# Second attention: the next row's values are projected behind the out product, the last norm is made inside the FFN ahead of it, and six step tables are new

## The chip, the cores and the metric

The kernel runs on one core of a Trainium2 chip. The metric is device time in microseconds for one execution, and the median of several executions is compared. A core has five engines that each run their own instruction stream in order: PE (TensorE, matmuls into PSUM), DVE (VectorE), ACT (ScalarE), POOL (GpSimd) and SP (which here only issues DMAs). They wait for one another through semaphores.

## What is computed

Two transformer layers on an input of 4 batch rows x 1024 tokens x 256 features, all in f32. Layer 0 has a Mamba-2 mixer as attention, layer 1 a gated linear attention; both have a mixture-of-experts FFN in which every expert is computed for every token. The reference, cut to what matters:

```
mod = (silu(c) @ wmod)                       # six vectors per batch row: sa, ca, ga, sb, cb, gb
h = layernorm(x) * (1 + ca) + sa
x = x + ga * attn(h)                         # layer 0: Mamba-2, layer 1: linear attention
h = layernorm(x) * (1 + cb) + sb
x = x + gb * ffn(h)

# layer 1 attention, 16 heads of 16
q, k = rope(x @ Wq), rope(x @ Wk);  v = x @ Wv
b = clip(sigmoid(x @ Wg + bg), 0.8, 0.9995)
S = S * b + phi(k) (x) v;  z = z * b + phi(k)       # phi = elu + 1, a scan over the tokens
y = (phi(q) @ S) / (phi(q) . z + eps);  return y @ Wo + bo

# ffn, 8 experts of 128 to 512, a shared one, top 2 of 8
h = x @ down_w + down_b;  gate = softmax(top2(softmax(x @ router_w + router_b - cost)))
out = sum_k gate_k * expert_k(gelu(h)) + 0.1 * shared(gelu(h))
return out @ up_w + up_b + (gelu(x) @ core_w + core_b)
```

## The kernel before

**Blocks and stages.** The 1024 tokens are cut into 8 blocks of 128. A block passes four stages: first attention (`attn0`), first FFN (`ffn(0, ...)`), second attention (`attn1`), second FFN (`ffn(1, ...)`). The attentions carry a state from block to block and work batch row by batch row (r = 0 to 3); the FFNs take all 4 rows as 512 columns. The norm in front of each stage has the number g = 0 to 3 and is split over the engines: DVE makes the sums (`norm_sums`, L1020), the root (`norm_root`, L1036) and the normalized rows (`norm_rows`, L1042), PE turns them (L1421), and ACT scales them into `hT` (L751).

**How the order is made.** Each engine's program is written as Python generators, one for each stage, that `yield` after every step. `beside(attn, ffn, ahead)` (L411) interleaves two of them by a table: before each step of the attention so many steps of the FFN are written as the table says. All five engines walk the same tables, so a step of the FFN stands at the same place on each of them. An FFN has 56 steps (`FFN_SLOTS`, from `FFN_ORDER`): `down`, pairs of hidden tiles such as `(12, 13)`, four steps for each expert's output (one a batch row), `gates`, the three parts of the next stage's norm, `turn_next`, `core`, `turn` and `up`. HEAD is the first 17 (up to the shared expert's output), TAIL the other 39. Of a pair of hidden tiles PE makes two products of 512 columns (L1665) and ACT two Gelus (L890); an expert's output is L1689 on PE, weighted on DVE (L1320).

**The walk** (L420). Block 0's first attention runs beside the setup, block 1's beside the first FFN of block 0, and block 0's second attention beside the rest of the setup and the head of an FFN. Then six loop iterations follow: in each, `attn0(i + 1)` stands beside the rest of `ffn(0, i)` and the head of `ffn(1, i - 1)` (table AHEAD0, 23 entries), and `attn1(i)` beside the rest of that FFN and the head of the next (AHEAD1, 32 entries). After the loop the rest of `ffn(0, 7)` runs alone, then `attn1(7)` beside `ffn(1, 6)` (LAST_AHEAD1), then norm 3 of block 7 alone (`start_ffn(3, 7)`), then `ffn(1, 7)` alone.

**A row of the second attention** on PE has seven steps: turn q and k (L1573), scores (L1584), numerators and state (L1593, L1604, and L1610; within them q and k of the next row are projected, L1428 with `lin_w,hT` 128x512), turn the numerators (L1616), project the next row's values (`project_v`, L1428 with `lin_w,hT` 128x256; not in the last row), turn the result `ly` (L1624), and the out product (L1428 with `lin_w,ygq`). In the step of the numerators DVE first turns the next row's q and k by their angles (L1199 to L1204), then updates the state (`lst`, L1238), and then divides (`ly`, L1247). `project_v` waits for `lst_made`, the turning of `ly` for `ly_made`, the out product for `lyT_made` (ACT, L870). ACT copies the projected values out of PSUM (`values`, L845).

**A row of the first attention** has three steps on PE: the product with the carried state and the new state (L1507, then L1513, which waits for POOL's `th`, L649, and DVE's `sz`), the diagonal part and the out product of the row before (L1518, L1494, L1496), and the turning of the next row's inputs (L1475 to L1479 and L1428).

## Time and profile before

| what | value |
|---|---|
| median of 3 runs | 1847.53 us (1846.13 to 1847.68) |
| the profiled execution | 1844.69 us, of which the profile's span is 1842.9 us |
| PE busy | 1585.4 us, 86% |
| DVE busy | 1263.8 us, 69% |
| ACT busy | 735.8 us, 40% |
| POOL busy | 256.9 us, 14% |
| chain that ended last | PE 64%, DVE 20%, issue 9%, ACT 5% |
| mean granted TensorE clock | 0.942 of full |

Positions in the profile are microseconds from the span's start. One loop iteration takes 211.6 us; one runs from about 995 to 1207 and the next from there to about 1418. The last stretch with an attention runs from about 1675 to 1767, and the last FFN from about 1778 to the end. A group in a timeline is a set of like instructions merged, and its bracket says how long the engine had been idle before it and what ended that. The clock is a share of full speed: 1.00 is 2.4 GHz and 0.50 is 1.2 GHz.

### The profile page before, as it was taken

The numbers are of one execution on the slowest core, as the hardware profiler recorded it, in microseconds if no ns is written. First come the engines' busy times: TensorE is split into PE (matmuls) and PEld (weight loads), VectorE is DVE, ScalarE is ACT, GpSimd is POOL, SyncE is SP. The second block draws the span as 40 slices with busy tenths as digits, with TensorE's granted clock in tenths as the row PEclk, the third lists the DMA queues.
The fourth block names the chain that finished last, engine by engine and source line by source line (L and its number), as shares of the span: only waits on it lengthen the run. The fifth ranks groups of instructions, "written<-read, shape, count | busy, mean of one in ns | idle before, by whom it ended". The sixth has DMA issues, their size and how long they took to land.

```text
span 1842.9 us, 29422 instructions
## 1 busy us (share of the span) xinstructions
PE 1585.4 (86%) x10204; PEld 1117.0 (61%) x10204; DVE 1263.8 (69%) x3416; ACT 735.8 (40%) x1288; POOL 256.9 (14%) x358
## 2 busy tenths in 40 slices
PE   4777976898998889898898889988998989898968
PEld 3564654566666666556665666656665666665646
DVE  4795884588666976678665986669666786655642
ACT  0314421463444434363343634453343634435432
POOL 2150230013100230013100230003200131000000
PEclk8797987999999999999999999999999999999989
DMA  5131120012110111012110111002101111000010
GB/s 235 32 113 24 55 52 12 1 33 64 35 35 14 55 41 35 24 33 63 35 35 14 38 46 46 24 16 63 50 15 36 27 58 35 24 24 12 1 35 12
DMA packets 70273, 73.87 MB, mean 40 GB/s; under 512 B 4821, under 2 KB 63207, under 8 KB 69354
## 3 DMA queue, kind: packets, MB, share of 16 engines
q1 hardware_dynamic: 66666, 59.28, 10.0%
q0 software_dynamic: 3456, 12.58, 3.6%
q8 instruction: 94, 1.54, 0.3%
q14 instruction: 57, 0.47, 0.1%
HBM read 54.01 MB, written 5.26 MB: 32 GB/s over the span
## 4 chain that ended last, share of the span: by engine, by line
PE 64%; DVE 20%; issue 9%; ACT 5%; POOL 1%; DMA 0%; SPq 0%; DVEq 0%; POOLq 0%; ACTq 0%
PE F L1665 13%; PE F L1689 13%; PE A L1428 10%; DVE area_s L1110 3%; PE F L1708 3%; PE A L1496 2%; PE A L1584 2%; PE A L1593 2%; PE F L1428 2%; PE A L1604 2%; PE A L1513 2%; PE A L1518 2%; PE F L1692 2%; PE F L1721 1%; DVE area_s L1089 1%
## 5 line engine op out<-in xcount | busy, mean ns | idle before, releaser
L1689 PEld LDWEIGHTS F<-ffn_w,u_ring 128*128 128x128 f32 x2688 | 332.0, 192 | 79.5 <-issue 58.4
L1689 PE MATMUL F<-ffn_w,u_ring 128*128 128x128 f32 x2688 | 354.6, 278 | 12.2 <-issue 6.8
L1665 PE MATMUL F<-gl,ffn_w 128*128 128x512 f32 x672 | 340.5, 633 | 25.3 <-issue 13.5
L890 ACT ACTIVATE u_ring<-F,ffn_c 128x512 f32<-128x512 f32 x336 | 225.5, 689 | 239.0 <-PE F L1665 237.1
L1665 PEld LDWEIGHTS F<-gl,ffn_w 128*128 128x128 f32 x672 | 122.6, 201 | 154.7 <-issue 94.3
L1320 DVE SCALAR_TENSOR_TENSOR fo<-F,gates,fo 128x128 f32<-128x128 f32 x448 | 125.8, 344 | 108.4 <-PE F L1689 105.1
L1428 PE MATMUL A<-hT,w_in 128*128 128x128 f32 (+1 forms) x704 | 155.0, 370 | 0.0
L709 POOL DMA_DIRECT2D x<-x x24 | 21.0, 874 | 846.0 <-DVE x L1054 653.0
L1428 PEld LDWEIGHTS A<-hT,w_in 128*128 128x128 f32 x704 | 98.7, 198 | 40.9 <-issue 40.7
L1428 PE MATMUL A<-lin_w,hT 128*128 128x512 f32 (+1 forms) x256 | 100.0, 519 | 25.9 <-DVE lst L1238 21.8
L1110 DVE TENSOR_TENSOR_SCAN area_s<-area_v,ident 128x256 f32<-128x256 f32 x96 | 94.4, 1043 | 0.0
L1428 PEld LDWEIGHTS A<-lin_w,hT 128*128 128x128 f32 x256 | 46.1, 197 | 60.5 <-issue 28.0
L861 ACT ACTIVATE tz<-A 128x512 f32<-128x512 f32 x32 | 19.1, 597 | 143.3 <-PE A L1604 143.3
L1496 PE MATMUL A<-w_out,xs 128*128 128x256 f32 x256 | 73.7, 438 | 0.0
L1199 DVE TENSOR_TENSOR xs<-A,rope 128x512 f32<-128x512 f32 x32 | 22.1, 692 | 73.4 <-PE A L1428 72.7
L751 ACT ACTIVATE hT<-A,mod_c 128x128 f32<-128x128 f32 x128 | 46.5, 470 | 62.5 <-PE A L1421 62.5
L1230 DVE TENSOR_TENSOR area_v<-A,upto 128x512 f32<-128x512 f32 x64 | 41.2, 686 | 29.5 <-PE A L1584 29.4
L751 ACT ACTIVATE hT<-F,mod_c 128x128 f32<-128x128 f32 x128 | 46.5, 472 | 32.9 <-PE F L1421 32.9
L1089 DVE SCALAR_TENSOR_TENSOR area_s<-area_v,mam_c,area_s 128x512 f32<-128x512 f32 x64 | 48.0, 750 | 15.9 <-ACT area_s L785 14.8
L1496 PEld LDWEIGHTS A<-w_out,xs 128*128 128x128 f32 x256 | 53.8, 221 | 7.6
L1708 PE MATMUL F<-ffn_w,gh 128*128 128x256 f32 x256 | 58.0, 380 | 0.3 <-ACT hT L751 0.3
L1221 DVE TENSOR_TENSOR xs<-xs,parity 128x256 f32<-128x256 f32 x64 | 24.3, 422 | 41.8 <-ACT xs L857 41.8
(247 smaller groups left out, 2786.6 us busy)
## 6 DMA issues: line engine op xcount, KB each, us to landing
area_v<-decays SPq DMA_DIRECT2D x24, 512.0 KB, 3.7
x<-x POOLq DMA_DIRECT2D x24, 512.0 KB, 4.6
x<-gate_bias SPq DMA_DIRECT2D x21, 512.0 KB, 3.6
eb<-decays SPq DMA_DIRECT2D x64, 128.0 KB, 3.1
ffn_w<-in_ffn_w SPq DMA_DIRECT2D x2, 3232.0 KB, 17.1
x<-in_x SPq DMA_DIRECT2D x8, 512.0 KB, 3.7
ygq<-decays SPq DMA_DIRECT2D x8, 512.0 KB, 4.1
out<-x SPq DMA_DIRECT2D x8, 512.0 KB, 2.9
```

What stands on the lines that cost most here:

```text
L751: last = act.activation(hT[s][:, k, r * P:(r + 1) * P], bank[k][:, r * P:(r + 1) * P], ACT.Identity, scale=mod_c[g][:, 1, k, r:r + 1], bia ...
L890: act.activation(u[j % RING][:, :], F[j % 2][:, :], ACT.Gelu, bias=ffn_c[y][:, col:col + 1]).then_inc(u_made[y].sem, 1)
L1089: c.step(dve, blk, dve.scalar_tensor_tensor(o, src[:, :, k:k + P], w[k], o, ALU.mult, ALU.add))
L1110: last = dve.tensor_tensor_scan(seg[:, q:q + 2 * P], src[:, q:q + 2 * P], ident2[:, :], 0.0, ALU.mult, ALU.add)
L1230: dve.tensor_tensor(v3(am[k], 4), v3_(A[k][:, :], 4), bc(upto[:, :].unsqueeze(1), P, 4, P), ALU.mult).then_inc(am_made.sem, 1)
L1320: last = dve.scalar_tensor_tensor(fo[:, w], src[:, w], gates[:, r, e:e + 1], fo[:, w], ALU.mult, ALU.add)
L1428: last = pe.matmul(dst, lhs(k), rhs(k), start=(k == 0), stop=(k == KD - 1))
L1496: last = pe.matmul(bank[:, 0:D], yg_of[r][:, m, :], w_out[:, m, :], start=(m == 0), stop=(m == 3))
L1513: pe.matmul(A[1][:, :], bt[:, :], xdec, start=True, stop=True).then_inc(dst_raw.sem, 1)
L1665: pe.matmul(F[j % 2][:, :], w[:, c0:c0 + P], gl[:, :], start=True, stop=True).then_inc(hid_raw[y].sem, 1)
L1689: last = pe.matmul(F[2 + n % 2][:, t], u[j % RING][:, t], w[:, c0:c0 + L], start=(j == js[0]), stop=(j == js[-1] and not shared))
L1708: pe.matmul(o, ghT[:, k, t], w[:, W_CORE + k * D:W_CORE + (k + 1) * D], start=(r % 2 == 0 and k == 0), stop=False, skip_group_check=True)
```

## The change

Three things are edited. In the second attention `project_v(r + 1)` moves out of a step of its own into the step of the out product, behind it, on PE and (as `values`) on ACT, so that a row has six steps. In the last part of the walk norm 3 of block 7 is made within `ffn(1, 6)`, at that FFN's own norm steps, and no longer between the two FFNs. And the six tables are new: AHEAD1 and LAST_AHEAD1 since a row has fewer steps, the others in some entries.

```diff
-            beside(attn1(NBLK - 1), ffn(1, NBLK - 2, None), LAST_AHEAD1)
-            start_ffn(3, NBLK - 1)
+            beside(attn1(NBLK - 1), ffn(1, NBLK - 2, (3, NBLK - 1)), LAST_AHEAD1)
             alone(ffn(1, NBLK - 1, None))
...
(ACT, second attention)
                     yield
+                    act.wait_ge(*ly_turned(blk, r))
+                    act.activation(lyT[:, :], A[3][:, D:2 * D], ACT.Copy).then_inc(lyT_made.sem, 1)
+                    yield
                     if r < B - 1:
                         values(r + 1)
-                        yield
-                    act.wait_ge(*ly_turned(blk, r))
-                    act.activation(lyT[:, :], A[3][:, D:2 * D], ACT.Copy).then_inc(lyT_made.sem, 1)
-                    yield
                     yield
...
(PE, second attention)
                     last.then_inc(num_turned.sem, 1)
                     yield
-                    if r < B - 1:
-                        project_v(r + 1)
-                        yield
                     pe.wait_ge(*ly_made(blk, r))
...
                     over_d(A[3][:, 0:D], lambda k: lyT[:, k * P:(k + 1) * P], lambda k: wo[:, k, :]
                            ).then_inc(out2_raw.sem, 1)
+                    if r < B - 1:
+                        project_v(r + 1)
                     yield
...
-LAST_AHEAD1 = [1, 3, 5, 8, 2,
+LAST_AHEAD1 = [3, 1, 5, 8, 2,
```

DVE loses one empty `yield` a row. `norm_sums` of norm 3 needs the residual of the last row of `attn1(7)` and is step 29 of the FFN, so the new LAST_AHEAD1 places only the 28 steps ahead of it beside the attention: 3, 1, 5, 8, 2 in front of the first row, 4, 1, 1, 1, 2 within row 0, and zero from there on. The other 28 steps follow the attention. AHEAD1 still places all 56.

What this moves on PE, at three places. The first is the last stretch, from the end of the numerators of row 1 of `attn1(7)` on. (`A` and `F` are PSUM banks, `lin_w,hT` 128x256 the values' projection, `ygq` holds `ly`, `u_ring` and `gl` belong to the FFN.) Before:

```order
L1616 MATMUL A<-ident,tz 128x128 x4
L1689 MATMUL F<-ffn_w,u_ring 128x128 x4
L1428 MATMUL A<-lin_w,hT 128x256 x2
L1624 MATMUL A<-ident,ygq 128x128 x2
L1689 MATMUL F<-ffn_w,u_ring 128x128 x4
L1428 MATMUL A<-lin_w,ygq 128x256 x2
L1689 MATMUL F<-ffn_w,u_ring 128x128 x4
L1573 MATMUL A<-ident,xs 128x128 x4
L1665 MATMUL F<-gl,ffn_w 128x512 x3
```

After:

```order
L1613 MATMUL A<-ident,tz 128x128 x4
L1618 MATMUL A<-ident,ygq 128x128 x2
L1425 MATMUL A<-lin_w,ygq 128x256 x2
L1425 MATMUL A<-lin_w,hT 128x256 x2
L1570 MATMUL A<-ident,xs 128x128 x4
L1581 MATMUL A<-xs 128x256 x8
L1590 MATMUL A<-xs,lst 64x128 x8
```

The FFN's products have left this row and the rows behind it. The second place is the last row of the second attention in the loop, from the state products (L1610) to the branch back. Before:

```order
L1610 MATMUL A<-v,xs 128x136 x2
L1689 MATMUL F<-ffn_w,u_ring 128x128
L1692 MATMUL F<-cw,gatesT 128x128
L1689 MATMUL F<-ffn_w,u_ring 128x128
L1692 MATMUL F<-cw,gatesT 128x128
L1616 MATMUL A<-ident,tz 128x128 x4
L1624 MATMUL A<-ident,ygq 128x128 x2
L1428 MATMUL A<-lin_w,ygq 128x256 x2
L430 REGISTER_ALU
L430 COMPARE_AND_BRANCH
```

After:

```order
L1607 MATMUL A<-v,xs 128x136 x2
L1685 MATMUL F<-ffn_w,u_ring 128x128
L1688 MATMUL F<-cw,gatesT 128x128
L1613 MATMUL A<-ident,tz 128x128 x4
L1618 MATMUL A<-ident,ygq 128x128 x2
L1685 MATMUL F<-ffn_w,u_ring 128x128
L1688 MATMUL F<-cw,gatesT 128x128
L1685 MATMUL F<-ffn_w,u_ring 128x128
L1688 MATMUL F<-cw,gatesT 128x128
L1425 MATMUL A<-lin_w,ygq 128x256 x2
L430 REGISTER_ALU
L430 COMPARE_AND_BRANCH
```

Two of the four steps of the shared expert now stand between the turning of `ly` and the out product. The third place is rows 1 and 2 of the first attention in the loop, from the row's inputs on (L1428 with `w_in` is their last part; L1708 is the FFN's `core`, L1714 its `turn`, L1721 its `up`, L1642 to L1649 the next FFN's `down`). Before:

```order
L1428 MATMUL A<-hT,w_in 128x128 x8
L1689 MATMUL F<-ffn_w,u_ring 128x128 x3
L1708 MATMUL F<-ffn_w,gh 128x256 x8
L111 REGISTER_ALU
L1507 MATMUL A<-xs,state 128x128 x4
L1513 MATMUL A<-th,bt 128x512
L1712 REGISTER_ALU
L1714 MATMUL F<-ident,fo 128x128 x4
L1721 MATMUL F<-ffn_w,gl 128x256 x4
L1642 MATMUL F<-hT,ffn_w 32x128 x8
L1428 MATMUL F<-hT,ffn_w 128x512 x2
L1649 MATMUL F<-ident,u_ring 128x128
```

After:

```order
L1425 MATMUL A<-hT,w_in 128x128 x8
L111 REGISTER_ALU
L1504 MATMUL A<-xs,state 128x128 x4
L1510 MATMUL A<-th,bt 128x512
L1685 MATMUL F<-ffn_w,u_ring 128x128 x3
L1704 MATMUL F<-ffn_w,gh 128x256 x8
L1708 REGISTER_ALU
L1710 MATMUL F<-ident,fo 128x128 x4
L1515 MATMUL A<-area_s,th 64x128 x8
```

The state products now stand directly behind the row's inputs, and `core` has gone behind them; `up` and `down` come after the diagonal part (L1515, before L1518) and the out product of row 0.

## Rows read from the trace of the kernel before

**Rows 1.** Busy time by stretch: one loop iteration.

```profile
core 0: us, PE busy (x) PEld busy (x) DVE busy (x) ACT busy (x) POOL busy (x), PEclk, DMA share, GB/s
852.70:1064.40 211.70, 189.86 (x1250) 133.50 (x1250) 153.25 (x417) 91.07 (x160) 30.03 (x39) 0.97 0.13 37
```

**Rows 2.** PE timeline, last stretch: start, length, group, [idle before <-releaser].

```profile
1717.87 0.60 PE L1573 MATMUL A<-ident,xs 128*128 128x128 f32 x4
...
1765.93 1.13 PE L1428 MATMUL A<-lin_w,ygq 128*128 128x256 f32 x4 [0.47 <-ACT ygq L870]
1772.93 1.97 PE L1421 MATMUL F<-ident,u_ring 128*128 128x128 f32 x8 [5.87 <-DVE u_ring L1046]
1777.90 1.08 PE L1642 MATMUL F<-hT,ffn_w 128*32 128x128 f32 x16 [3.00 <-ACT hT L751]
1778.91 3.12 PE L1428 MATMUL F<-hT,ffn_w 128*128 128x512 f32 x4
```

**Rows 3.** PE timeline, second attention of block 0.

```profile
313.85 1.06 PE L1573 MATMUL A<-ident,xs 128*128 128x128 f32 x4
...
333.32 0.60 PE L1573 MATMUL A<-ident,xs 128*128 128x128 f32 x4
...
346.34 1.13 PE L1428 MATMUL A<-lin_w,hT 128*128 128x256 f32 x4 [1.73 <-DVE lst L1238]
...
352.04 0.60 PE L1573 MATMUL A<-ident,xs 128*128 128x128 f32 x4
```

**Rows 4.** Busy PE and its granted clock in one 3 us piece, same stage.

```profile
318.00:321.00 3.00, 2.13 (x24) 0.50 0.00 0
```

**Rows 5.** PE timeline, first FFN of block 7, alone.

```profile
1641.84 1.88 PE L1665 MATMUL F<-gl,ffn_w 128*128 128x512 f32 x4
...
1667.00 0.64 PE L1642 MATMUL F<-hT,ffn_w 128*32 128x128 f32 x16
```

**Rows 6.** PE timeline, second attention of one loop iteration.

```profile
1149.48 1.13 PE L1428 MATMUL A<-lin_w,hT 128*128 128x256 f32 x4 [1.29 <-DVE lst L1238]
...
1173.57 1.13 PE L1428 MATMUL A<-lin_w,ygq 128*128 128x256 f32 x4 [1.08 <-ACT ygq L870]
...
1187.81 1.13 PE L1428 MATMUL A<-lin_w,hT 128*128 128x256 f32 x4 [1.74 <-DVE lst L1238]
1188.78 0.38 PE L1624 MATMUL A<-ident,ygq 128*128 128x128 f32 x2
...
1201.65 0.38 PE L1689 MATMUL F<-ffn_w,u_ring 128*128 128x128 f32 x2
...
1203.21 0.66 PE L1616 MATMUL A<-ident,tz 128*128 128x128 f32 x4
1204.88 0.44 PE L1624 MATMUL A<-ident,ygq 128*128 128x128 f32 x2 [1.01 <-DVE ygq L1247]
1205.79 1.13 PE L1428 MATMUL A<-lin_w,ygq 128*128 128x256 f32 x4 [0.47 <-ACT ygq L870]
1209.38 2.92 PE L1665 MATMUL F<-gl,ffn_w 128*128 128x512 f32 x3 [2.46 <-issue]
```

**Rows 7.** DVE timeline, batch row 2 of that attention.

```profile
1188.16 0.42 DVE L1247 TENSOR_TENSOR ygq<-A,lden 128x256 f32<-128x256 f32 x1
```

**Rows 8.** PE timeline, first attention of the next iteration.

```profile
1268.66 0.83 PE L1689 MATMUL F<-ffn_w,u_ring 128*128 128x128 f32 x6
...
1275.82 1.99 PE L1721 MATMUL F<-ffn_w,gl 128*128 128x256 f32 x8 [0.69 <-ACT gl L906]
...
1288.55 1.13 PE L1507 MATMUL A<-xs,state 128*128 128x128 f32 x8 [0.69 <-DVE x L1137]
1290.27 1.10 PE L1513 MATMUL A<-th,bt 128*128 128x512 f32 x2 [0.59 <-POOL th L649]
...
1306.60 0.89 PE L1671 MATMUL F<-ident,gates 128*9 128x128 f32 x4 [3.39 <-DVE gates L1302]
```

**Rows 9.** POOL timeline, same place.

```profile
1271.32 1.04 POOL L649 TENSOR_TENSOR th<-th,dec_last 128x512 f32<-128x512 f32 x1 [1.43 <-DVE th L1119]
```

More of the change, by code:

```diff
@@ L865, in attn1 @@
                     yield
-                    if r < B - 1:
-                        values(r + 1)
-                        yield
                     act.wait_ge(*ly_turned(blk, r))
@@ L871, in attn1 @@
                     yield
+                    if r < B - 1:
+                        values(r + 1)
                     yield
@@ L1618, in attn1 @@
                     yield
-                    if r < B - 1:
-                        project_v(r + 1)
-                        yield
                     pe.wait_ge(*ly_made(blk, r))
@@ L1629, in attn1 @@
                            ).then_inc(out2_raw.sem, 1)
+                    if r < B - 1:
+                        project_v(r + 1)
                     yield
@@ L1778 @@
 ALL, HEAD, TAIL = range(len(FFN_SLOTS)), range(17), range(17, len(FFN_SLOTS))
-AHEAD0 = [5, 4, 5, 0, 0,
-          5, 1, 0, 7, 0, 6, 2,
-          0, 0, 2, 3, 0, 1, 1,
+AHEAD0 = [5, 3, 5, 1, 0,
+          5, 1, 3, 4, 0, 6, 2,
+          0, 0, 0, 3, 2, 1, 1,
           4, 6, 0, 4,
           ]
-AHEAD1 = [1, 7, 9, 2, 0,
-          4, 3, 3, 0, 1, 1, 1,
-          3, 2, 1, 0, 2, 0, 0,
-          1, 1, 1, 0, 0, 0, 2,
-          1, 3, 5, 2, 0, 0]
-FIRST_AHEAD0 = [1, 1, 7, 4, 4,
-                1, 2, 0, 3, 0, 3, 5,
-                3, 1, 5, 1, 0, 5, 4,
-                3, 1, 1, 1,
-                ]
-LAST_AHEAD1 = [1, 3, 5, 8, 2,
-               4, 1, 0, 1, 7, 2, 0,
-               0, 2, 1, 1, 1, 0, 1,
-               2, 3, 4, 0, 3, 0, 0,
-               1, 2, 1, 0, 0, 0]
-SETUP_SLOTS = [7, 2]
-SETUP_AHEAD0 = [0, 0, 1, 0, 0, 1, 0, 0, 1, 0, 0, 1, 0, 0, 1, 0, 0, 1, 0, 0, 1, 0, 0]
+AHEAD1 = [3, 5, 9, 2, 0,
+          4, 3, 3, 0, 2, 1, 3,
+          2, 1, 0, 2, 0, 1, 1,
+          1, 0, 0, 2, 1, 4, 3,
+          1, 0, 2]
+FIRST_AHEAD0 = [0, 3, 6, 4, 4,
+                1, 0, 3, 2, 0, 3, 4,
+                4, 1, 5, 2, 0, 4, 6,
+                1, 1, 1, 1,
+                ]
+LAST_AHEAD1 = [3, 1, 5, 8, 2,
+               4, 1, 1, 1, 2, 0, 0,
+               0, 0, 0, 0, 0, 0, 0,
+               0, 0, 0, 0, 0, 0, 0,
+               0, 0, 0]
+SETUP_SLOTS = [7, 2]
+SETUP_AHEAD0 = [0, 0, 1, 0, 0,
+                1, 0, 0, 1, 0, 0, 1,
+                0, 0, 1, 0, 0, 1, 0,
+                0, 1, 0, 0,
+                ]
 SETUP_AHEAD1 = [0, 0, 1, 0, 0,
-                1, 0, 0, 0, 1, 0, 0,
-                0, 0, 0, 0, 0, 0, 1,
-                0, 0, 0, 0, 0, 0, 1,
-                1, 4, 2, 4, 2, 2]
+                1, 0, 1, 0, 0, 1, 0,
+                1, 1, 0, 0, 1, 0, 1,
+                0, 0, 0, 0, 0, 4, 2,
+                2, 2, 2]
 NSMALL = 10
```

## The prediction, made before the changed kernel had run

> **What bounds the kernel now.** I read the views in this order. The busy time by stretch gives the loop: 189.86 of 211.70 us of PE are busy at a mean clock of 0.97 [rows 1]. So PE is the bound and it has about 22 us of holes in an iteration; DVE is busy 153 us. A change of order can only fill holes of PE, open new ones, or change the clock. Then the PE timeline of three places shows which wait ends each hole. In the last stretch nothing covers norm 3 of block 7: the out product of the last row starts at 1765.93 and the next FFN at 1777.90, with waits of 5.87 and 3.00 us for DVE's and ACT's parts of the norm [rows 2]. In the second attention of the loop the values' projection waits 1.29 and 1.74 us for DVE's state update [rows 6]. In the first attention the gates are waited for 3.39 us, and that wait ends with DVE [rows 8].
>
> **Part 1, the last stretch: what goes.** From the start of row 1 of `attn1(7)` at 1717.87 to the FFN at 1777.90 are 60.0 us, and the FFN's first groups then run at the lower clock: 1.08 against 0.64 us, and 3.12 against 1.88 us for a group of the same shape [rows 2, 5], 1.6 us more. Together 61.6 us, in which the attention's rows 1 to 3, 22 FFN steps and the bare norm lie.
>
> **What comes.** Rows 1 to 3 have no FFN beside them, since the table ends after 28 steps. The stage of block 0 shows nearly bare rows. Row 1 takes 333.32 - 313.85 = 19.5 us; in it lies one `down` of about 2.5 us (0.64 + 1.88), which covered the 0.9 us between `ly`'s turning and the out product (1205.79 - 1204.88) [rows 3, 5, 6]. Bare it is 19.5 - 2.5 + 0.9 = 17.9 us. Row 2 takes 352.04 - 333.32 = 18.7 us with two pairs of hidden tiles of 1.88, bare 18.7 - 3.8 + 0.9 = 15.8. The new order of the values adds to each: their projection takes 1188.78 - 1187.81 = 0.97 us and lay inside the wait for `ly`, which DVE had ready at 1188.58 [rows 6, 7]. So `ly` is turned 0.2 us sooner, the projection follows the out product at its full length, and a row is 0.8 us longer: 18.7 and 16.6, together 35.3. Row 3 projects nothing for a next row: the mean 17.6 less 1.0 for values, 1.9 for q and k, and about 1.5 (an estimate) for what DVE does to them before `lst` gives 13.2. The bare rows make 48.5 us. Behind them come the 28 steps left. They run alone for `ffn(0, 7)` with a norm inside, from 1641.84 to 1667.00 [rows 5]: 25.2 us, and the norm's chain fits, since there too it starts shortly after an attention's last residual. Six of these steps (2.8 us) used to stand ahead of row 1; row 0 without them waits about 0.9 us for `ly`, so row 1 starts 1.9 us sooner. Sum: 48.5 + 25.2 - 1.9 = 71.8 against 61.6, **+10.2 us, taken as +10**.
>
> **Its bounds.** At full clock the slow pieces go: 15 + 15 + 11 = 41 us, so +3. If each row runs like row 1 (18.7, 18.7, 14.6) and the FFN then starts at the lower clock as the loop does (three products in 2.92 us, where four take 1.88 [rows 5, 6], some 2.7 us until it is over), it is +16.
>
> **A rule against the middle of this.** In the nearly bare rows a piece of 3 us had 2.13 us busy at a clock of 0.50 [rows 4], the level of 1.2 GHz, while other pieces there were at 2.4. The Trainium skill, TensorE: Matmul & The Clock Gate, section What's actually happening, says that the throttled clock is the default and that activity releases it. By it, rows without the FFN would stay at 1.2 GHz and this part would be at its upper bound of +16, not +10; the rows show both levels. That case is a rival below.
>
> **Part 2, the second attention in the loop.** The number of products is the same; only holes move. Row 0: the wait of 1.29 us becomes one for `ly`, 0.6 longer, and parts of it come back at the out product: +0.3. In row 1 `down` is ahead and ACT's work for it holds `lyT`: 1.08 us of wait remain although the projection lay in front [rows 6]. Without it the out product starts 0.2 sooner and the projection comes after: +0.65. Row 2: 1.74 us of wait become about 2.7, `ly` is 0.2 sooner and 0.97 comes later: +0.65 with what is lost in between. Together +1.6. In row 3 two shared steps go behind `ly`'s turning; two such steps take 1203.21 - 1201.65 = 1.6 us [rows 6], so `ly` is turned 1.6 us sooner, and the wait of 0.47 is covered. From `ly`'s turning to the next iteration's first product are 1209.38 - 1204.88 = 4.5 us, of which 2.46 are the loop's branch. If the branch is reached once `lyT` is there, with the queued shared steps still running, the 4.5 stay and this part is +1.6 - 1.6 = 0. If it starts only after the last product, 1.1 us more. I take 0, since the last semaphore in front of the branch is `lyT`'s. ACT's `values` wait for a product that comes later, and q's turned copy is queued behind them on ACT; 0.4 us, hidden, since PE turns q after the projection anyway.
>
> **Part 3, the first attention in the loop.** Row 1's inputs end at 1268.66. Before, 4 us of FFN stood there. Now the product with the old state (about 0.9 us) comes at once and L1513 behind it waits for POOL's `th`, which ends at 1271.32 + 1.04 = 1272.36 [rows 9], after DVE's part: a new hole of 2.8 us. Queued behind it are the expert's last output, `core` and the diagonal part. The wait of 0.69 in front of `up` goes [rows 8], as the diagonal part now stands there: row 2's inputs come 2.1 us later. Behind them the waits of 0.69 and 0.59 [rows 8] vanish and a short one for DVE's residual appears: row 2's diagonal part comes 1.1 us later. DVE works on from there without a longer wait to the gates, for which PE waits 3.39 us. So **+1.1 us**. Bounds: -2.3, if DVE gains all of what the diagonal part of row 1 is sooner (it comes at about 1278 and not at 1280.3), and +2.1. The steps moved beside the convolution (three outputs one product sooner) and those around norm 0 find PE busy before and after: 0.
>
> The loop has six iterations: 6 x (0 + 1.1) = **+6.6**, bounds -14 and +19.
>
> **Part 4, the start.** In block 0's second attention two pairs of hidden tiles (2 x 1.88) go from a busy row 3 into row 1's waits, one of which already covered 0.9; three rows pay 0.8 each for the values: -3.8 + 0.9 + 2.4 = -0.5. With the tail's smaller moves **-1**, bounds -4 and +3. FIRST_AHEAD0 moves a few outputs between rows that have no wait: 0. SETUP_AHEAD0 is the same numbers.
>
> **Sum.** 10 + 6.6 - 1 = +15.6, on the profiled execution's 1844.69: 1860.3. The median of the runs is 2.84 above that execution, so the forecast is 1863 us. (The span is 1842.9; 1.8 us lie around it.)
>
> **Rivals.**
> 1. *The bare rows at the lower clock.* For it: [rows 4] and the skill's rule. Against: other pieces of the same rows at full clock. +16 in the last stretch: 1847.5 + 16 + 6.6 - 1 = 1869 us. Chance 0.13.
> 2. *The norm is worth more than the bare rows.* The rows run at the lower bound, +3, and the loop's new hole is absorbed in DVE's slack (part 3 near 0): 1847.5 + 3 + 0 - 1 = 1849.5, no change that can be told. For it: the bare norm is the largest hole of the page's end. Chance 0.14.
> 3. *The loop pays, faster.* Place: the diagonal part of row 1, 2.3 us sooner. DVE starts its scans for row 2 sooner, its 3.39 us wait at the gates shrinks by all of that, and the decision falls where DVE, not PE, sets the gates: from about 1.7 us an iteration gained it outweighs the last stretch. 6 x -2.3 = -14, last stretch at +5, start -1: 1837.5 us. Against: row 2's inputs are later on PE, and DVE needs them. Chance 0.15.
> 4. *The change doesn't do what it says*: the norm inside the FFN stalls PE anyway, because DVE weighs an expert first. It costs no more than the norm's chain behind the attention, 5.87 us on top: 1868 us. Chance 0.06.
>
> **How the numbers follow.** My own case has 0.52, 1863 us, between 1853 and 1869. The range reaches to the cases on both sides until 0.1 is left out at either end: 1840 to 1874. A difference of 0.2% (3.7 us) is about what a measurement of this kernel can tell from no change. Faster by more: rival 3 and the edge of 2, 0.16. Within: the rest of rival 2, 0.14. Slower: my case, 1 and 4, 0.70.
>
> **What the next profile would show.** Right: no wait of 5.87 us for norm 3 in front of the last FFN; in place of it rows 1 to 3 of `attn1(7)` of 16 to 19 us with PE half idle, then 25 us of FFN without an attention. In the loop a wait of about 2.8 us at L1510 (before L1513) for POOL in row 1, and the gates' wait still there. Iterations of 212 to 214 us. Wrong: an iteration under 210 us, or bare rows of 14 us or less. What would make the forecast wrong most is the loop, since each microsecond there counts six times, and the clock, whose falls behind a hole cost 1 to 3 us each and can vanish or appear with a small shift.

## The result and the profile after

| | median us | runs | ratio to before (95% interval) |
|---|---|---|---|
| before | 1846.83 | 4, 1841.41 to 1847.68 | |
| changed | 1863.47 | 4, 1859.71 to 1869.11 | 1.0105 (1.0072 to 1.0138) |

The forecast of 1863 us is met and the change is slower: by 19.4 us by the ratio, by 16.6 us between the two medians. The sum behind the number is right in some terms only. The profiled execution of the changed kernel took 1869.11 us with a span of 1867.4, the slowest of its four, 24.5 above the span of before.

The page's first part, for the changed kernel:

```profile
span 1867.4 us, 29419 instructions
...
PE 1596.3 (85%) x10204; PEld 1127.0 (60%) x10204; DVE 1265.0 (68%) x3416; ACT 731.0 (39%) x1282; POOL 253.9 (14%) x358
```

PE is busy 10.9 us longer with the same number of products, at a mean granted clock of 0.939 where before had 0.942: time at the lower clock. Two loop iterations of the changed kernel by stretch, to be held against [rows 1] (columns as there):

```profile
704.34:916.63 212.29, 189.97 (x1250) 133.57 (x1249) 153.08 (x418) 91.39 (x160) 29.50 (x39) 0.97 0.13 37
916.63:1133.66 217.03, 192.91 (x1250) 135.42 (x1249) 153.32 (x418) 91.40 (x160) 29.51 (x39) 0.95 0.13 36
```

The same code takes 212.3 us in one iteration and 217.0 in the next, at a mean clock of 0.97 and 0.95. In before the five full iterations were 211.2 to 211.8 us. To place the 24.5 us I cut both traces at the gates' product of each second attention (L1544, in the changed kernel L1541): up to the first of these the changed kernel is 0.9 us sooner, over the six pieces from there 14.1 us later (1290.0 against 1275.9), over the seventh piece, which holds the loop's last second attention and then `ffn(0, 7)` alone, 3.9 (136.1 against 132.2), and from there to the last output 7.4 (163.0 against 155.6). Below, an iteration means the stretch from one L1544 to the next, and a position in it is counted from there.

Cut where the loop begins and ends, the traces can be held against the sum's own terms. The loop's first product starts at 365.88 us where before has 367.65, the first product behind the loop at 1646.86 and 1630.00. So the part ahead of the loop is 1.8 us shorter (forecast -1), the loop 18.6 us longer, 3.1 an iteration (forecast +6.6, 1.1 an iteration), and what follows 7.6 us longer (forecast +10).

**The last stretch**, PE timeline of the changed kernel, answers to [rows 2]:

```profile
1732.72 0.60 PE L1570 MATMUL A<-ident,xs 128*128 128x128 f32 x4
1734.84 1.15 PE L1581 MATMUL A<-xs 32*128 32x256 f32 x16 [1.53 <-DVE xs L1219]
1736.86 1.97 PE L1590 MATMUL A<-xs,lst 128*64 128x128 f32 x16 [0.87 <-DVE area_v L1228]
...
1746.47 0.44 PE L1618 MATMUL A<-ident,ygq 128*128 128x128 f32 x2 [2.56 <-DVE ygq L1245]
...
1750.66 0.60 PE L1570 MATMUL A<-ident,xs 128*128 128x128 f32 x4
...
1767.25 0.69 PE L1570 MATMUL A<-ident,xs 128*128 128x128 f32 x4
...
1780.28 1.88 PE L1661 MATMUL F<-gl,ffn_w 128*128 128x512 f32 x4
...
1798.67 1.56 PE L1704 MATMUL F<-ffn_w,gh 128*128 128x256 f32 x6 [0.32 <-ACT hT L750]
...
1805.44 0.64 PE L1638 MATMUL F<-hT,ffn_w 128*32 128x128 f32 x16
1806.02 1.98 PE L1425 MATMUL F<-hT,ffn_w 128*128 128x512 f32 x4
```

The bare rows take 17.9, 16.6 and 13.0 us, and each has waits for DVE and ACT (in row 1 they are 1.53, 0.87, 2.56 and 0.47). The norm costs PE 0.32 us where it cost 5.87 and 3.00. The last FFN starts at full clock (0.64 and 1.98 against 1.08 and 3.12).

**Row 3 of the second attention and the branch**, PE timeline of the changed kernel, the ends of two iterations, answers to [rows 6]:

```profile
786.44 0.44 PE L1618 MATMUL A<-ident,ygq 128*128 128x128 f32 x2 [1.01 <-DVE ygq L1245]
...
788.58 2.08 PE L1425 MATMUL A<-lin_w,ygq 128*128 128x256 f32 x4
791.18 5.58 PE L1661 MATMUL F<-gl,ffn_w 128*128 128x512 f32 x8 [0.52 <-issue]
...
1433.73 3.88 PE L1661 MATMUL F<-gl,ffn_w 128*128 128x512 f32 x8 [1.61 <-issue]
```

From `ly`'s turning to the first product behind the branch are 4.7 us, and the branch's wait shrank to 0.52. Over the trace's five iterations this distance is 4.6 to 5.3 us, in before 4.5 to 5.0: the products queued behind `lyT` don't add to it. The eight products behind the branch take 5.58 us here and 3.88 in another iteration.

**Row 2 of it**, PE and its clock in pieces behind the wait of 2.56 us for `ly` (at 981.75, 1198.79 and 1413.85), three iterations:

```profile
982.00:985.00 3.00, 3.00 (x12) 2.37 (x11) 2.75 (x21) 0.38 (x1) 0.00 (x0) 0.56 0.05 8
1199.00:1202.00 3.00, 2.97 (x19) 2.58 (x18) 2.75 (x21) 0.66 (x2) 0.00 (x0) 1.00 0.05 8
1412.70:1417.00 4.30, 3.12 (x18) 2.73 (x19) 4.02 (x24) 0.70 (x3) 0.00 (x0) 1.00 0.04 6
```

The same wait is followed by a fall of the clock in one of these iterations and by none in the two others. In the iteration with the fall row 3 starts at 69.6 us of the iteration, in the others at 68.1; in before it was 66.4. Of the loop's six second attentions three have row 3 at 69.5 to 69.7 us and three at 68.1.

**Row 1 of the first attention**, PE and POOL timelines of the changed kernel, answer to [rows 8] and [rows 9]; the last three lines are the same place one iteration later:

```profile
849.69 1.06 PE L1504 MATMUL A<-xs,state 128*128 128x128 f32 x8
853.54 1.10 PE L1510 MATMUL A<-th,bt 128*128 128x512 f32 x2 [2.80 <-POOL th L648]
854.48 0.83 PE L1685 MATMUL F<-ffn_w,u_ring 128*128 128x128 f32 x6
855.14 3.62 PE L1704 MATMUL F<-ffn_w,gh 128*128 128x256 f32 x16
...
889.01 0.60 PE L1667 MATMUL F<-ident,gates 128*9 128x128 f32 x4 [3.40 <-DVE gates L1299]
...
1067.22 1.59 PE L1510 MATMUL A<-th,bt 128*128 128x512 f32 x2 [2.80 <-POOL th L648]
1068.60 1.49 PE L1685 MATMUL F<-ffn_w,u_ring 128*128 128x128 f32 x6
1069.88 4.23 PE L1704 MATMUL F<-ffn_w,gh 128*128 128x256 f32 x16
```

```profile
852.35 1.04 POOL L648 TENSOR_TENSOR th<-th,dec_last 128x512 f32<-128x512 f32 x1 [1.43 <-DVE th L1117]
```

The new hole is there with its 2.80 us in all six iterations, and the gates' wait of 3.40 too. In the second of the two iterations the three groups behind the hole take 7.31 us, in the first 5.55. The granted clock in the 3 us behind the hole is 1.00 in two of the six iterations and 0.50 to 0.58 in four.

### The profile page after: what moved, and what is told of

Its sections match the earlier page's. It is cut to its first block, busy times and chain, and to the rows that moved or that the text cites. A ratio compares the mean times of both kernels' runs of the same rounds, so it can differ in the third digit from the quotient of the medians.

```text
span 1867.4 us, 29419 instructions
## 1 busy us (share of the span) xinstructions
PE 1596.3 (85%) x10204; PEld 1127.0 (60%) x10204; DVE 1265.0 (68%) x3416; ACT 731.0 (39%) x1282; POOL 253.9 (14%) x358
## 4 chain that ended last, share of the span: by engine, by line
PE 62%; DVE 20%; issue 10%; ACT 5%; POOL 2%; DMA 0%; DVEq 0%; SPq 0%; POOLq 0%; ACTq 0%
PE F L1661 13%; PE F L1685 12%; PE A L1425 10%; DVE area_s L1108 3%; PE F L1704 3%; PE A L1493 2%; PE A L1590 2%; PE A L1581 2%; PE A L1601 2%; PE F L1688 2%; PE A L1510 1%; PE A L1515 1%; DVE area_s L1087 1%; PE F L1425 1%; PE A L1504 1%
## 5 line engine op out<-in xcount | busy, mean ns | idle before, releaser
L1661 PE MATMUL F<-gl,ffn_w 128*128 128x512 f32 x672 | 336.2, 626 | 22.3 <-issue 8.2
L1425 PEld LDWEIGHTS A<-hT,w_in 128*128 128x128 f32 x704 | 98.7, 199 | 37.6 <-issue 37.4
L1425 PEld LDWEIGHTS A<-lin_w,hT 128*128 128x128 f32 x256 | 51.2, 210 | 36.0 <-issue 25.7
L1510 PE MATMUL A<-th,bt 128*128 128x512 f32 x64 | 41.6, 738 | 20.0 <-POOL th L648 20.0
L750 ACT ACTIVATE hT<-F,mod_c 128x128 f32<-128x128 f32 x128 | 46.5, 472 | 29.3 <-PE F L1418 29.3
```

The source lines that it names most:

```text
L750: last = act.activation(hT[s][:, k, r * P:(r + 1) * P], bank[k][:, r * P:(r + 1) * P], ACT.Identity, scale=mod_c[g][:, 1, k, r:r + 1], bia ...
L1425: last = pe.matmul(dst, lhs(k), rhs(k), start=(k == 0), stop=(k == KD - 1))
L1510: pe.matmul(A[1][:, :], bt[:, :], xdec, start=True, stop=True).then_inc(dst_raw.sem, 1)
L1661: pe.matmul(F[j % 2][:, :], w[:, c0:c0 + P], gl[:, :], start=True, stop=True).then_inc(hid_raw[y].sem, 1)
```

## The experiments

My theory was the prediction's sum: a last part of +10, the loop at +1.1 an iteration from the new hole, the second attention at zero. The rival that the trace brought up is that the clock falls behind some holes, and that this costs more than the holes. Each run was compared with executions of before measured beside it; a difference in us is the ratio less one, times their median.

**1. Parts undone, or alone.** Part 1 undone in the changed kernel (old lines, old table with the values' entry added to the next):

```diff
-            beside(attn1(NBLK - 1), ffn(1, NBLK - 2, (3, NBLK - 1)), LAST_AHEAD1)
+            beside(attn1(NBLK - 1), ffn(1, NBLK - 2, None), LAST_AHEAD1)
+            start_ffn(3, NBLK - 1)
```

> The changed kernel with its last part undone: norm 3 of block 7 alone between the two FFNs, and all 56 FFN steps beside the last attention (old table, fitted to six steps a row). Theory (the bare rows cost more than the norm that they replace): the last stretch is 7.6 us shorter, as the two traces differ there (24.5 us in the span less 16.9 at the start of the first FFN of block 7), so about 1856 us where the changed kernel has 1863.5; the trace shows rows 1 to 3 with the FFN beside them and the wait of 5.9 us for the norm again. Rival (the norm inside the FFN is worth as much, and what was lost there came from the clock in this one trace): the same or slower than the changed kernel, 1863 to 1866 us.

Measured: 1858.65 us, ratio 1.0068 (1.0050 to 1.0087). The changed kernel is at 1.0105, so part 1 is worth about 0.0037, 6.8 us, though the two intervals overlap. Its profile has five iterations of 211.6 to 212.3 us, with the same 2.80 us hole in them, and in none of the six does the clock fall behind it:

```profile
1069.56 1.10 PE L1511 MATMUL A<-th,bt 128*128 128x512 f32 x2 [2.80 <-POOL th L649]
1070.49 0.83 PE L1686 MATMUL F<-ffn_w,u_ring 128*128 128x128 f32 x6
1071.16 3.62 PE L1705 MATMUL F<-ffn_w,gh 128*128 128x256 f32 x16
```

So the two traces differ in the loop too, by 12.1 us (1268.9 against 1281.0), though the code there is the same. Behind the loop, where part 1 lies, they differ by 6.3 us (206.8 against 213.1).

The old AHEAD0 in the changed kernel:

```diff
-AHEAD0 = [5, 3, 5, 1, 0,
-          5, 1, 3, 4, 0, 6, 2,
-          0, 0, 0, 3, 2, 1, 1,
+AHEAD0 = [5, 4, 5, 0, 0,
+          5, 1, 0, 7, 0, 6, 2,
+          0, 0, 2, 3, 0, 1, 1,
```

> The changed kernel with the old table of the first attention (AHEAD0 of before), all else as changed. Theory of the prediction (the hole of 2.80 us for POOL's th costs 1.1 us an iteration): 6 x 1.1 = 7 us less than the changed kernel, 1857 us. Theory by the new trace (the hole also brings PE to the lower clock in the FFN's pieces behind it, 1.5 to 2 us more in four of five iterations: from the turning of row 0's inputs to the gates' turning 52.0 to 52.3 us where before had 49.2): 6 x 3 = 18 us less, about 1846 us, with iterations of 209 to 211.5 us. Rival (the lower clock comes and goes with the branch and not with this hole): within 3 us of the changed kernel, iterations still 212 to 217 us, although the hole at L1510 is gone.

Measured: 1855.90 us, ratio 1.0050 (1.0037 to 1.0063). The whole table AHEAD0 is worth 0.0055, 10 us: between the two theories, 7 and 18 us. With the old table the iterations are 211.6 to 212.1 us.

Part 1 alone in before:

```diff
-            beside(attn1(NBLK - 1), ffn(1, NBLK - 2, None), LAST_AHEAD1)
-            start_ffn(3, NBLK - 1)
+            beside(attn1(NBLK - 1), ffn(1, NBLK - 2, (3, NBLK - 1)), LAST_AHEAD1)
...
-LAST_AHEAD1 = [1, 3, 5, 8, 2,
-               4, 1, 0, 1, 7, 2, 0,
+LAST_AHEAD1 = [3, 1, 5, 8, 2,
+               4, 1, 1, 1, 0, 2, 0,
...
```

> The kernel before with only the last part of the change: norm 3 inside the FFN, 28 FFN steps placed as the changed kernel has them, the other 28 behind the attention. Values stay in their own step. Theory: rows 1 to 3 bare cost 47.6 us less 3 x 0.8 for the values, the rest as in the changed kernel: 6 to 9 us slower than before, 1853 to 1856 us. Rival (the norm is worth more than the bare rows, and the loop made the loss): within 3 us of before or faster.

Measured: 1849.06 us, ratio 1.0018 (1.0007 to 1.0029), +3.3 us: below the theory, and near my lower bound of +3. In its trace the part behind the loop is 4.1 us longer than in before (209.6 against 205.5). Busy time by stretch, rows 1 to 3 and the 28 steps behind them:

```profile
1715.82:1731.54 15.72, 10.99 (x92) 7.25 (x90) 9.50 (x21) 2.48 (x5) 0.00 (x0) 0.89 0.01 1
1731.54:1747.11 15.57, 10.90 (x92) 6.94 (x90) 9.50 (x21) 2.59 (x5) 0.00 (x0) 0.89 0.00 1
1747.11:1760.50 13.39, 8.98 (x85) 6.07 (x84) 6.93 (x18) 2.86 (x4) 0.00 (x0) 0.88 0.01 2
1760.50:1785.03 24.53, 23.53 (x133) 17.46 (x131) 10.99 (x47) 9.68 (x18) 0.00 (x0) 1.00 0.00 1
```

With the values in their own step the bare rows 1 and 2 take 15.7 and 15.6 us; behind the out product, in the changed kernel, 17.9 and 16.6.

**2. The 28 steps spread over the rows**, in the changed kernel and then, with three more ahead of row 0, in before:

```diff
-LAST_AHEAD1 = [3, 1, 5, 8, 2,
-               4, 1, 1, 1, 2, 0, 0,
-               0, 0, 0, 0, 0, 0, 0,
-               0, 0, 0, 0, 0, 0, 0,
-               0, 0, 0]
+LAST_AHEAD1 = [1, 2, 4, 3, 2,
+               0, 1, 1, 0, 2, 0,
+               0, 1, 1, 0, 1, 0,
+               0, 2, 1, 0, 2, 0,
+               0, 2, 1, 0, 1, 0]
```

> The changed kernel with the same 28 FFN steps beside the last attention, but spread: 12 ahead of row 0 and 4, 3, 5, 4 in the rows (19 and 9 in row 0 in the changed kernel). Norm 3 stays inside the FFN. Theory (a bare row has 5.4 us of waits for DVE and ACT, rows 1 to 3 together 14.4 us, and the FFN's steps fit into them): of the 12 steps moved from in front of row 1 into rows 1 to 3, some 11 us of PE work, 6 to 8 us disappear in the waits, and the clock falls less often: 1855 to 1858 us. Rival (the waits ahead of row 0 needed those steps): as much opens there as closes in the rows, 1862 to 1865 us.

Measured: 1859.58 us, ratio 1.0088 (1.0058 to 1.0118), 3 us under the changed kernel, which the noise doesn't tell from none, and short of the theory. The trace shows more than the median: the part behind the loop takes 206.4 us where the changed kernel has 213.1 and before 205.5. What the spread gains there is nearly what part 1 costs, in this one trace. A wait of 3.99 us for DVE opens ahead of row 0.

The version in before has part 1's other two lines as above, and this table:

```diff
+LAST_AHEAD1 = [1, 2, 4, 3, 5,
+               0, 1, 1, 0, 0, 1, 0,
+               0, 1, 0, 0, 1, 1, 0,
+               0, 2, 0, 0, 1, 0, 0,
+               0, 2, 1, 0, 1, 0]
```

> The kernel before with norm 3 inside the FFN and 28 FFN steps spread: 15 ahead of row 0 and 3, 3, 3, 4 in the rows. Theory (in the first spread version PE waited 3.99 us ahead of row 0, its last part from the gates' product of block 7 to the last output was 157.9 us where before had 155.6; three steps more ahead of row 0 fill that wait): last part 153 to 155 us, 1843 to 1846 us, as before or 0.1% faster. Rival (28 steps are not enough for four rows' waits, whatever their order): 2 to 4 us slower than before.

Measured: 1849.52 us, ratio 1.0023 (1.0013 to 1.0033). That is 4.2 us slower than before, just over the rival's 2 to 4. From the gates' product of block 7 to the last output are 161.2 us, with the steps in front 160.0; the part behind the loop is 209.7 and 209.6. So here spreading the steps gained nothing, and why it did in the changed kernel's trace is not shown.

**3. The hole alone.** In before, two numbers of AHEAD0's row 1:

```diff
-          0, 0, 2, 3, 0, 1, 1,
+          0, 0, 0, 3, 2, 1, 1,
```

> The kernel before with one move in AHEAD0 alone: two FFN steps (the expert's last output with the three products left, and core) go from ahead of row 1's state products to behind them, as in the change. It opens the hole of 2.8 us for POOL's th and nothing else. Theory A (this one move makes the loss of the first attention; taking the whole old table back into the changed kernel gained 0.55%, 10 us): 8 to 11 us slower than before, 1854 to 1857 us. Theory B (the prediction's +1.1 us an iteration): 7 us slower, 1853 us. Rival (the lower clock depends on the order of the whole loop, so that in the loop of before, whose clock repeats each iteration, the hole is caught): within 3 us of before, with iterations still 211.6 us although the wait of 2.80 us at the state products is there.

Measured: 1862.42 us, ratio 1.0101 (1.0087 to 1.0116), +18.6 us, more than any theory had and almost the loss of the whole change. The five iterations are 214.8 to 215.6 us. PE timeline, row 1, then the clock in the 3 us behind the hole:

```profile
1066.81 1.06 PE L1507 MATMUL A<-xs,state 128*128 128x128 f32 x8
1070.66 2.05 PE L1513 MATMUL A<-th,bt 128*128 128x512 f32 x2 [2.80 <-POOL th L649]
1072.50 1.49 PE L1689 MATMUL F<-ffn_w,u_ring 128*128 128x128 f32 x6
1073.78 3.69 PE L1708 MATMUL F<-ffn_w,gh 128*128 128x256 f32 x16
...
1070.66:1073.66 3.00, 3.00 (x8) 1.97 (x9) 1.75 (x3) 0.00 (x0) 0.86 (x1) 0.50 0.42 127
```

From row 1's turned inputs to row 2's are 21.0 us where before has 17.3. The fall behind the hole comes in five of six iterations. A second one comes in all six, in code that wasn't touched: row 2 of the second attention has its old wait of 1.73 us, but the values' projection behind it takes 2.08 us where before has 1.13 [rows 6], and row 3 starts at 67.6 or 67.7 us where before has 66.4.

```profile
985.42 2.08 PE L1428 MATMUL A<-lin_w,hT 128*128 128x256 f32 x4 [1.73 <-DVE lst L1238]
```

Half of it:

```diff
-          0, 0, 2, 3, 0, 1, 1,
+          0, 0, 1, 3, 1, 1, 1,
```

> The kernel before with AHEAD0's row 1 changed by half: the expert's last output (three products, 0.67 us) stays ahead of the state products, core alone goes behind them. The wait for POOL's th is then 2.80 - 0.67 = 2.1 us. With the whole hole the iterations are 215.0 us where before has 211.6. Theory (the hole's own length is a small part; what costs is that PE falls to the lower clock behind it): iterations of about 215 us again, or of 211.6 if the fall doesn't come, nothing between: 1860 to 1863 us, or 1845 to 1847. Rival (cost in proportion to the hole): three quarters of it, 214.2 us an iteration, 1859 us.

Measured: 1851.57 us, ratio 1.0032 (1.0012 to 1.0053), wait 2.13 us. Both fail: +5.9 us is neither nothing nor three quarters of 18.6, and the iterations are mixed (209.7, 213.8, 211.4, 211.6 and 213.6), with a fall behind the hole in three of six.

The hole of 2.8 us, by the same two numbers, filled with work that computes nothing new:

```diff
+                    if r == 1 and not isinstance(blk, int):
+                        for _ in range(12):
+                            pe.matmul(A[0][:, 0:P], state[r][:, 0:P], xs[:, 5, t], start=True, stop=True)
                     for m in range(DI // P):
```

> As the run with the hole of 2.8 us in before's loop, but in row 1 twelve matmuls stand ahead of the state products that compute nothing new (the first of these products again, into the same place); by the group's 0.89 us for four they keep PE busy for 2.67 us while POOL's th is made. No other engine waits longer, since the state products are read 3.3 us after they end. So the row is as late as with the hole, but PE is not idle in it. Theory (the idle hole takes PE to the lower clock, and that is the larger part of its cost): the groups behind it run at full clock (three products of 128 columns in 0.67 us and not in 1.28), row 1 is 1.7 us shorter, iterations of 211.6 to 213.3 us where the hole gave 215.0: 1846 to 1852 us. Rival (the lateness alone costs, the clock falls for another reason): iterations of 215 us, 1862 us.

Measured: 1847.97 us, ratio 1.0014 (1.0002 to 1.0025), +2.6 us by the ratio. Iterations 210.9 to 212.3. PE timeline, row 1, and the clock:

```profile
1059.47 2.84 PE L1508 MATMUL A<-xs,state 128*128 128x128 f32 x24
...
1063.32 1.10 PE L1516 MATMUL A<-th,bt 128*128 128x512 f32 x2
1064.26 0.83 PE L1692 MATMUL F<-ffn_w,u_ring 128*128 128x128 f32 x6
1064.92 3.62 PE L1711 MATMUL F<-ffn_w,gh 128*128 128x256 f32 x16
...
1063.32:1066.32 3.00, 3.00 (x15) 2.37 (x16) 2.76 (x7) 0.00 (x0) 1.04 (x1) 1.00 0.44 132
```

Row 2's inputs come 19.4 us after row 1's: still 2.1 later than in before. PE has more work than with the hole, and 16 of the 18.6 us are gone. So most of the cost is the lower clock. The 2.6 us left aren't the price of the lateness alone, since the clock gives some of it back. Here are the stretches from the gates' turning to the next L1544, of before and of this run:

```profile
1306.60:1335.93 29.33, 29.33 (x154) 21.40 (x155) 17.08 (x57) 10.15 (x20) 5.13 (x7) 0.88 0.22 49
1098.80:1126.47 27.67, 27.67 (x155) 20.29 (x155) 16.82 (x57) 10.13 (x20) 5.13 (x7) 0.94 0.22 53
```

The gates are turned at 183.3 to 184.1 us of the iteration (before 182.0 to 182.5, with the hole unfilled 185.5 to 186.3). In before and in the run with the hole a fall behind the gates' wait of 3.40 us makes the stretch 29.2 to 29.3 us; here it takes 27.7 to 28.7 behind the same wait. The Trainium skill, TensorE: Matmul & The Clock Gate, section What's actually happening, has activity release the throttled clock; this pair of runs agrees: 2.05 and 1.49 us at a clock of 0.50 behind the idle hole, 1.10 and 0.83 us at 1.00 behind the filled one.

**4. The second attention.** In the changed kernel, part 1 and AHEAD0 undone, as in the first two diffs; then the start's tables too; then AHEAD1 too, so that only the move of the values is left.

> The changed kernel with part 1 (the last part) and AHEAD0 both taken back: left are the values behind the out product, AHEAD1, and the tables of the start. Theory (parts add up: 19.4 us for the whole change, less 6.8 for part 1, less 10.2 for AHEAD0): 2.4 us slower than before, 1848 us. Rival (parts don't add up, since the clock ties them): over 6 us slower, 1852 us or more, or no slower at all.

Measured: 1852.97 us, ratio 1.0039 (1.0026 to 1.0052), +7.2: the rival. Against this run the new AHEAD0 costs 5.4 us (1.0068 less 1.0039, with part 1 undone in both) and part 1 costs 2.0 (1.0050 less 1.0039, with the old AHEAD0 in both), which the two intervals don't tell from nothing; behind the loop the two traces differ by 5.8 us (212.0 against 206.1).

```diff
-FIRST_AHEAD0 = [0, 3, 6, 4, 4,
-                1, 0, 3, 2, 0, 3, 4,
+FIRST_AHEAD0 = [1, 1, 7, 4, 4,
+                1, 2, 0, 3, 0, 3, 5,
...
-                1, 0, 1, 0, 0, 1, 0,
-                1, 1, 0, 0, 1, 0, 1,
-                0, 0, 0, 0, 0, 4, 2,
-                2, 2, 2]
+                1, 0, 0, 0, 1, 0,
+                0, 0, 0, 0, 0, 1,
+                0, 0, 0, 0, 0, 1,
+                1, 4, 2, 4, 2, 2]
```

> As the run with the values and the start left, but the start's tables (first attention of block 1, second attention of block 0) are the old ones too, so that only the values' move and AHEAD1 are left. Theory (the prediction's zero for the second attention in the loop and -1 for the start): 1 us slower than the run with the new start, within 3 us of before. By the traces of the runs so far the last row's ly comes at 80.4 or 82.0 us into an iteration, where before had 80.4: so 0 to 1.6 us x 6, and iterations of 211.6 us whatever it is. Rival (the start's tables make what is left): as before to 1 us, and the run with the new start 2 us or more above it.

Measured: 1859.94 us (1848.41 to 1861.22), ratio 1.0081 (1.0068 to 1.0094), 7.7 us slower than with the new tables of the start: both theories fail. Its profiled run is the 1848.41, with iterations of 211.6 to 212.2; the others lie from 1855.2 to 1861.2, and where their 7 to 13 us are no trace shows.

```diff
-AHEAD1 = [3, 5, 9, 2, 0,
+AHEAD1 = [1, 7, 9, 2, 0,
...
-          1, 0, 0, 2, 1, 4, 3,
-          1, 0, 2]
...
+          1, 1, 1, 0, 0, 2,
+          1, 3, 5, 2, 0, 0]
```

> The values behind the out product, with AHEAD1 as it was (its entries added together where the values' step is gone): row 3's two shared steps stay ahead of ly, and the steps ahead of row 0 stay. All else as before. Theory of the prediction (+0.3, +0.65 and +0.65 in rows 0 to 2, and no gain of 1.6 in row 3): ly of row 3 about 1.6 us later than in before, and 6 x 1.6 = 10 us slower, 1854 us. Rival by the clock (the loop's length is set by which pieces fall to the lower clock): iterations of 211.6 us or 213 to 215 us, nothing between, and single runs some 10 us apart, as the run with the new AHEAD1 had them (1848 and 1860 us).

Measured: 1872.82 us, ratio 1.0146 (1.0119 to 1.0173), +27 us, the slowest of all and far over the theory's 10. The iterations are 213.3 to 215.2 us. `ly` of row 3 is turned 83.8 us into this iteration (before 80.4). PE timeline, row 2:

```profile
991.01 0.44 PE L1619 MATMUL A<-ident,ygq 128*128 128x128 f32 x2 [2.56 <-DVE ygq L1246]
991.28 0.61 PE L1686 MATMUL F<-ffn_w,u_ring 128*128 128x128 f32 x4
991.92 1.69 PE L1426 MATMUL A<-lin_w,ygq 128*128 128x256 f32 x4
993.40 1.91 PE L1426 MATMUL A<-lin_w,hT 128*128 128x256 f32 x4
```

Where before waits 1.74 us and then projects the values [rows 6], PE now waits 2.56 us at a stretch, and the two products behind run at the lower clock (1.69 and 1.91 us; the changed kernel has 1.13 and 1.03 for them in row 0 of its last stretch, at 1730.89 and 1731.85). Row 3 starts 2.7 to 3.4 us later than in before: 1.7 from the order, the rest from the clock. By the trace 24 us lie in the loop and 6 in block 0's second attention, which took 101.8 us to the loop here, 95.9 in before, and 96.4 in the run above, whose table there is the same.

Row 3 of AHEAD1 alone, in before:

```diff
-          1, 3, 5, 2, 0, 0]
+          1, 4, 3, 1, 0, 2]
```

> The kernel before with row 3 of AHEAD1 alone as in the change: two shared steps behind the turning of ly, one step more ahead of the scores. The values stay in their own step. Theory of the prediction (ly is turned 1.6 us sooner, and the branch waits for lyT and not for the shared steps): 6 x -1.6 = -10 us, 1835 us, iterations of 210 us. Rival (what is won there is paid back at the lower clock: in the run with the values and the start left, the last shared steps and the first hidden tiles behind them took 5.50 us for eight products at the end of the loop where before took 3.78): iterations stay at 211.6 us or get longer, 1845 to 1850 us.

Measured: 1837.67 us (1826.98 to 1844.61), ratio 0.9955 (0.9935 to 0.9976), -8.3 us: near the theory, and **faster than both kernels**. PE timeline, row 3:

```profile
780.55 0.44 PE L1624 MATMUL A<-ident,ygq 128*128 128x128 f32 x2 [1.01 <-DVE ygq L1247]
...
782.39 1.13 PE L1428 MATMUL A<-lin_w,ygq 128*128 128x256 f32 x4
785.47 6.67 PE L1665 MATMUL F<-gl,ffn_w 128*128 128x512 f32 x8 [1.95 <-issue]
```

`ly` is turned 78.8 us into this iteration (before 80.4), 1.6 sooner, as the prediction has it. That is so in two of six. In the other four the clock falls in row 2, which is as in before, row 3 starts at 67.7 us and `ly` is turned at 80.1 or 80.0. The iterations are 209.4 to 211.6. The profiled execution is 3.7 us over the run's median, and its loop is only 3.4 us shorter than in before; where the faster ones gain the rest no trace shows.

## Why the prediction was right, and where it was not

**Part 1, +10 predicted, 2.0 to 6.8 measured** by three pairs of whole kernels (2.0, 3.3, 6.8; only the 3.3 is clear of noise). In the traces of these pairs the part behind the loop is 5.8, 4.1 and 6.3 us longer, and 7.6 between the changed kernel and before. The pieces stand: row 1 sooner by 2.0 us (1732.72 less 1717.87 is 14.9, where the first product behind the loop was 16.9 late), rows of 17.9, 16.6 and 13.0 for 18.7, 16.6 and 13.2, FFN of 25.2. What was mis-sized most is the clock's return. I counted 1.6 us for the first groups of the last FFN at the lower clock; in the changed kernel that FFN starts at full clock and is 3.1 us shorter to the last output (1859.97 - 1805.44 = 54.5 against 1835.54 - 1777.90 = 57.6). In part 1 alone row 2 is near my bare estimate without the values' 0.8 (15.8; measured 15.6), and row 1 is 2.2 under it (17.9; measured 15.7): I took it from block 0, where that row began at the lower clock [rows 3, 4]. By whole kernels the truth is under my lower bound of +3 in one pair, just above it in one and well inside in the third. Rival 1 (all rows at the lower clock, +16) is excluded.

**Part 2, 0 predicted; with part 3 this is the step that failed.** The holes are right to a tenth: rows 1 to 3 start 0.3, 0.9 and 1.7 us late in iterations without a fall (predicted 0.3, 0.95, 1.6), and the swap in row 3 gives 1.6 back, so `ly` of row 3 is at 80.4 as before. In experiments the swap alone gave -8.3 us (predicted 6 x -1.6 = -9.6), but the move alone +27 (predicted +9.6), and both together +15, or +7.2 with the new start. The step that failed is "the number of products is the same; only holes move". The wait in row 2 grew from 1.74 to 2.56 us at a stretch, since the projection no longer ends it, and the clock fell behind it in all six iterations of the kernel with the move alone and in three of the changed one. The longer wait isn't the whole cause: in the kernel with AHEAD0's hole alone the clock falls in that row behind the old 1.73 us. The branch was right: it doesn't wait for the shared steps.

**Part 3, +6.6 predicted, +10 for the whole table AHEAD0 in the changed kernel, +5.4 without part 1, and +18.6 for its row 1 alone in before.** The hole is 2.80 us as forecast; row 2's inputs come 2.1 us later as forecast, once the clock is held by the filled hole, and the gates then come 1 to 2 us later, where I had 1.1. Missing were the fall behind the hole, +1.6 us in the row, the falls that came with it in row 2 of the second attention, and that the fall behind the gates can be absent. I took the clock to be a matter of the last stretch, though I named it as the thing that counts most.

**Part 4, -1 predicted.** The part ahead of the loop is 1.8 us shorter in the profiled execution. Of this, 0.9 lies in block 0's second attention (95.0 us from its gates' product to the loop, before 95.9), which is what the term was about. But other kernels with the same tables there take up to 98.7 us for that stage, and reach it 3.8 us apart (270.9 and 274.7), so one trace doesn't settle a term of 1 us. With the values moved the new tables made the whole kernel 7.7 us faster; the old start's profiled execution was its one fast one, so where is open.

**Rivals.** 2 (the norm is worth more) is out, since the part behind the loop was longer with part 1 in every pair. 3 (the loop pays) is out: the gates' wait is 3.40 us as before. 4 is out: 0.32 us.

So 1863 came out of errors of both signs, and that they cancelled is luck: part 1 was some 3 to 8 us too high and the loop too low by about as much. With part 1 undone the rest of the change costs 12.6 us, where my sum had 6.6 - 1 = 5.6.

## What to carry to other kernels

Where PE is the bound, a hole can cost twice: by the lateness in the order and by the lower clock behind it. In this kernel the second was 16 of 18.6 us. Before a wait is made longer, or work is taken from in front of it, look at what the groups behind the wait take at either level. Filling a hole with useless products is a quick way to see which share is the clock's. Try each line of a new table by itself: here one row of it was worth 8 us and was buried under two others. And compare the stretch that was edited, in the two traces, beside the whole kernels: here the loop's clock alone moved the whole by 12 us between two kernels with the same loop.

## What the runs showed that I had not expected

The parts don't add up. The hole cost 18.6 us in the loop of before, and the table with it 5.4 in one whose second attention was changed. The same hole was followed by the lower clock in five of six iterations of one kernel, in four of the changed one and in none of the one with part 1 undone, whose loop is the same code: 1268.9 us where the changed kernel has 1281.0. One kernel had executions at 1848.4 and at 1861.2 us on one chip.

Loops with different orders came out at the same length: most iterations are 211.5 to 211.8 us in before, in the kernel with part 1 undone, in that with the old AHEAD0, and in that with only the values and the start left, although their stages lie up to 2.6 us apart within an iteration. The traces show where it is made up. With part 1 undone the gates come at 184.0 us of the iteration where before has 182.3, and the stretch behind them, of the same products, takes 27.6 us at a mean clock of 0.94 where before has 29.3 at 0.88:

```profile
1105.02:1132.64 27.62, 27.62 (x155) 19.94 (x155) 16.77 (x57) 10.13 (x20) 5.13 (x7) 0.94 0.23 54
```

In that kernel the clock falls in row 2 of the second attention in every iteration (row 3 at 69.5 to 69.7 us), then neither behind the hole nor behind the gates: a fall in one place was followed by none in another. Lateness alone doesn't bring this about: in the kernel with the hole alone the gates come at 185.5 to 186.3 us and the stretch takes 29.3. What decides it is not shown.
